# Four graph layers on one core: 22 instead of 23 gathered rows, a third neighbour selected by matmul per half, and a maximum moved to the end of layer 1

## The chip, the cores and the metric

The kernel runs on 1 core of one Trainium2 chip. The metric is the device time of one execution in microseconds (us). Before the change it was 2303.61, 2313.99 and 2313.05 us in three runs, median 2313.05 us. The engines are TensorE (PE; its weight loads PEld), VectorE (DVE), ScalarE (ACT), GpSimd (POOL), and SyncE (SP), which here only issues transfers.

## What is computed

Eight graphs of 1024 nodes with 128 features each, and an adjacency matrix of 1024 x 1024 integers per graph. Each of four layers normalizes the features, clamps them at zero and adds a graph layer's result to them:

```python
h = jnp.maximum(_layernorm(x, axis=-1), 0.0)
x = x + _L0_gnn_ref(adj, h, L0_gnn_W, L0_gnn_b)   # maximum over neighbours
h = jnp.maximum(_layernorm(x, axis=-1), 0.0)
x = x + _L1_gnn_ref(h, adj, L1_gnn_W, L1_gnn_a)   # attention, one head, elu
h = jnp.maximum(_layernorm(x, axis=-1), 0.0)
x = x + _L2_gnn_ref(h, adj, ...)                  # attention, four heads
h = jnp.maximum(_layernorm(x, axis=-1), 0.0)
x = x + _L3_gnn_ref(h, adj, ...)                  # attention, one head
```

The change touches layer 0. It takes the 25 neighbours of lowest number of each node, the maximum of their features, and multiplies features and maximum with a matrix:

```python
scores = jnp.where(mask, pri, neg_inf)          # pri = -arange(N)
vals, idx = jax.lax.top_k(scores, S)            # S = 25
feats = jax.vmap(lambda x, i: x[i])(X, idx)
agg = feats.max(axis=2)
```

## The kernel before

**Two streams.** While graph b goes through layers 1 to 3, the maxima over neighbours of graph b+1 are prepared beside it. One pass is a *turn* (`turn` in each engine's block); there are eight, six of them in a hardware loop. In the last turn no further graph is prepared. A graph's nodes are 8 tiles of 128; tiles 0 to 3 are half 0, tiles 4 to 7 half 1.

**Gathering.** Features of four nodes that follow each other form a quad; a table in DRAM holds, for each quad, the maxima of all 16 subsets. Each node's neighbours become codes, one for each quad that holds any (`make_codes` on TensorE, L1195; `list_sets` on VectorE, L510 on, with the largest codes found eight at a time). The first FIRST = 23 codes of a node (L17) are gathered: `gather` on GpSimd issues 23 indirect DMAs of 128 rows for each tile (L438), into one of three slots. It waits for the tile's list (`index_ready`) and for the slot (`gather_free`): tile t may start once tile t-3 has had its maximum taken. `take_maximum` on VectorE (L547 on) halves the rows twice (L560) and reduces the remaining ones (L564), which frees the slot.

**Selection by matmul.** Neighbours 24 and 25 (NP = S - FIRST = 2) may lie beyond the 23 codes. For each half and each of the two, `pick` on VectorE (L595) compares the neighbours' ranks with one number, which gives a one-hot matrix, `unit` on TensorE (L1214) multiplies the features with it in 24 matmuls of 512 columns, and `fold` on VectorE (L604 for the first of a half, L607 for others) takes the result into `aggT`. NU = 2 NP = 4 units a graph. `join` (L615) brings the gathered maxima of the half in. One-hot matrices lie in two places for each half, used in alternation.

**Where the side work stands.** Each engine's program is one list of instructions. For layers 1 to 3, tables give the side work of each step (layer, i): i = -1 is ahead of the layer, i = 0 and up are the steps at which TensorE sums products of one tile of nodes (8 steps in layers 1 and 3, 16 in layer 2, whose four heads go in two groups). MAXIMA (L103), ONE_HOTS (L104) and UNIT_MAXIMA (L105) say at which step VectorE takes a tile's maximum, picks and folds; within a step the order is lists, folds, picks, maxima (`beside`, L637 on). The second tile's maximum is at (2, 0), that is behind the marking of layer 2's edges.

**The main chain of a layer.** VectorE takes statistics and norms in halves (L459 to L481; the last instruction, L481, gives the shift), ScalarE normalizes (L966), TensorE turns the features (L1227) and multiplies them with the weights (L1335), ScalarE copies (L1046), VectorE adds a bias in layer 2 (L691) and finds the largest score (L694). ScalarE then makes rough edges (L1025), VectorE marks them with the mask (L680 in layer 2, L668 and L671 in layers 1 and 3), and TensorE sums products (L1389, in layer 2 L1397 and L1402). ScalarE scales the sums (L1087), VectorE adds them (L785) and so on to the next norm. Layer 0's own result is added at the turn's start (L845, once for each half).

**Units in the turn.** On TensorE unit 0 follows the turning of layer 2's first half (L1314), unit 1 comes after the largest score is spread in layer 2 (L1353), units 2 and 3 at the same two places in layer 3 (L1319, L1355). In the prologue all units of graph 0 run one after the other (L1469 on). VectorE folds unit 0 at (2, -1), unit 1 before the second head's marks (L759), unit 2 before the last parts of layer 3 (L740), unit 3 at (3, 0).

Of the kernel before, what the change touches and what calls it, by code (L numbers as in the profile page):

```python
# [13 lines left out]
AX = mybir.AxisListType  # L14

S = 25
FIRST = 23  # L17
EPS = 1e-5
SLOPE = 0.2
RSQRT_SEED = 0x5F3759DF  # L20
# [24 lines left out]
def graph_layers(nc, x, adj, w0, b0, w1, a1, w2, b2, a2, w3, a3, out):  # L45
# [11 lines left out]
    SETS = 2 ** QUAD  # L57
    KV = 8 * ((FIRST + 7) // 8)
    SLOTS = 3
    ROWS = SETS * Q  # L60
    RANKED = float(N)
    NP = S - FIRST
    NU = 2 * NP
# [36 lines left out]
    NEAR = {(1, 4): (4, 5), (2, 9): (6, 7), (3, 5): (8, 9)}  # L100
    CODES = {(1, 5): 4, (2, 10): 6, (3, 6): 8}
    LISTS = {(1, 0): 3, (1, 6): 4, (2, -1): 5, (2, 11): 6, (3, -1): 7, (3, 6): 8}
    MAXIMA = {(1, 2): 0, (2, 0): 1, (2, 3): 2, (2, 7): 3, (2, 14): 4, (3, 1): 5, (3, 7): 6}  # L103
    ONE_HOTS = {(1, 5): 0, (2, -1): 1, (2, 10): 2, (2, 12): 3}  # L104
    UNIT_MAXIMA = {(2, -1): 0, (3, 0): 3}  # L105
    HALF_NORMS = ((1, 6), (2, 13))
    EARLY = 2

# [6 lines left out]
    def ahead(b, t, more2):  # L115

        return [(b + 1 + t // T, t % T)] if t < T or more2 else []
# [10 lines left out]
    with ExitStack() as ctx:  # L128
        def sb(name, shape, dt=F32):
            return ctx.enter_context(nc.sbuf_tensor(name, shape, dt))  # L130

        def ps(name, shape, dt=F32):
            return ctx.enter_context(nc.psum_tensor(name, shape, dt))

        def sem(name):
            return ctx.enter_context(nc.semaphore(name))
# [25 lines left out]
        index = sb("index", [P, T // 2, KV], U32)  # L162
        gathered = sb("gathered", [P, SLOTS, FIRST * C])
        agg = sb("agg", [P, T // 2, C])
# [50 lines left out]
        ps_s = ps("ps_s", [P, 2, 512])  # L215
        ps_acc = ps("ps_acc", [P, 2, 512])
# [4 lines left out]

        ps_wa = [ps_s[:, 0, :], ps_acc[:, 0, :], ps_acc[:, 1, :]]

        unit_out = [ps_s[:, 0, :], ps_acc[:, 1, :], ps_s[:, 0, :], ps_s[:, 1, :]]

        def s1_row(k):

# [37 lines left out]
        unit_used = sem("unit_used")  # L265
# [148 lines left out]
        def _(pool):  # L414
# [17 lines left out]
            def gather(b, t, rows):  # L432
# [3 lines left out]
                pool.wait_ge(gather_free, b * T + t + (t < 2))  # L436
                for k in range(FIRST):
                    nc.gpsimd.indirect_dma_start(  # L438
# [16 lines left out]
        def _(dve):  # L455
# [60 lines left out]
            def list_sets(b, t):  # L516
# [3 lines left out]
                if t >= T // 2:  # L520
                    old = t - T // 2
                    of_slot = len(range(old % SLOTS, T, SLOTS))
                    dve.wait_ge(gather_done[old % SLOTS], b * (16 * FIRST * of_slot) + 16 * FIRST * (old // SLOTS + 1))
                dve.wait_ge(codes_ps, n + 1)
# [22 lines left out]
            def take_maximum(b, t):  # L547
# [5 lines left out]
                elif not (isinstance(b, int) and b == 0):  # L553
                    dve.wait_ge(agg_ps, 2 * b)
                dve.wait_ge(gather_done[t % SLOTS], b * (16 * FIRST * of_slot) + 16 * FIRST * (t // SLOTS + 1))
                rows = gathered[:, t % SLOTS, :].rearrange("p (k c) -> p k c", k=FIRST)
# [32 lines left out]
            def pick(b, u):  # L589

                half, k = u // NP, FIRST + u % NP
                dve.wait_ge(rank_kept, 2 * (b * T + 4 * half + 4))
                if u % NP >= 2:
                    dve.wait_ge(unit_ps, b * NU + u - 1)
                nc.vector.tensor_scalar(one_hots[half][:, u % 2, :, :], ranks[:, half, :, :], RANKED - k, None,  # L595
                                        ALU.is_equal).then_inc(one_hot_ready, 1)

            def fold(b, u):

                half = u // NP  # L600
                at = slice(half * 512, (half + 1) * 512)
                dve.wait_ge(unit_ps, b * NU + u + 1)
                if u % NP == 0:
                    ins = nc.vector.tensor_copy(aggT[:, at], unit_out[u])  # L604
                else:
                    dve.wait_ge(unit_used, b * NU + u)
                    ins = nc.vector.tensor_tensor(aggT[:, at], aggT[:, at], unit_out[u], ALU.max)  # L607
                ins.then_inc(unit_used, 1)
# [28 lines left out]
            def beside(b, layer, i, more2):  # L637

                for t in NEAR[layer, i] if (layer, i) in NEAR else []:
                    for at in ahead(b, t, more2):  # L640
                        mark_near(*at)
                for at in ahead(b, LISTS[layer, i], more2) if (layer, i) in LISTS else []:
                    if LISTS[layer, i] == T:
                        next_rows()
                    list_sets(*at)
                if (layer, i) in UNIT_MAXIMA:
                    fold(b + 1, UNIT_MAXIMA[layer, i])
                if (layer, i) in ONE_HOTS:
                    pick(b + 1, ONE_HOTS[layer, i])
                if (layer, i) in MAXIMA:  # L650
                    take_maximum(b + 1, MAXIMA[layer, i])

            def attention(b, layer, more, more2):
# [102 lines left out]
                    mark_edges(0, range(c * TC, (c + 1) * TC))  # L756
                HG = H // GROUPS[layer]
                if more and layer == 2:
                    fold(b + 1, NP - 1)  # L759
                for g in range(1, HG):  # L760
                    mark_edges(g, range(T))

# [406 lines left out]
        def _(pe):  # L1169
# [37 lines left out]
            def unit(b, u):  # L1207

                half = u // NP
                pe.wait_ge(part_ready, b + 1)  # L1210
                pe.wait_ge(one_hot_ready, b * NU + u + 1)
                for j in range(T):
                    for k in range(3):
                        ins = nc.tensor.matmul(unit_out[u], h0_part[:, k, j, :], one_hots[half][:, u % 2, j, :],  # L1214
                                               start=(j == k == 0), stop=(j == T - 1 and k == 2))
                ins.then_inc(unit_ps, 1)
# [74 lines left out]
            def attention(b, layer, more, more2):  # L1291
# [12 lines left out]
                for half in range(int(layer == 1), 2):  # L1304
                    if more and layer == 3 and not half:

                        pe.wait_ge(agg_sb, 2 * b + 3)
                    turn_features(b, layer, half, h, b * (3 * T) + (B + layer - 1) * T)
                    if more and not half:
                        if layer == 2:  # L1310
                            make_codes(b + 1, 5)

                            pe.wait_ge(rank_kept, 2 * (b + 1) * T + 12)
                            unit(b + 1, NP - 2)  # L1314
                        else:
                            make_codes(b + 1, 7)

                            pe.wait_ge(rank_kept, 2 * (b + 2) * T)
                            unit(b + 1, NP)  # L1319
# [17 lines left out]
                for g in range(min(H, 2)):  # L1337
                    if more and g:

                        pe.wait_ge(unit_used, (b + 1) * NU + NP - 1)  # L1340
                    spread_s1(g)
                pe.wait_ge(top_ready, m + 1)
                nc.tensor.transpose(ps_small[0:H, 0:P], top_s2[:, 0:H], ident[:, :]).then_inc(top_turned, 1)
# [6 lines left out]
                if more and layer == 2:  # L1350

                    pe.wait_ge(wh_sb, b * 24 + 16)
                    unit(b + 1, NP - 1)  # L1353
                if more and layer == 3:
                    unit(b + 1, NP + 1)  # L1355
                WJ = 2 * H * D1
                HG = H // GROUPS[layer]
                for i in range(GROUPS[layer] * T):
# [13 lines left out]
                    if i >= 2:  # L1372

                        pe.wait_ge(acc_used, n - 1)
                    if more and layer == 2 and i == 1:
                        pe.wait_ge(unit_used, (b + 1) * NU + NP)
                    acc = ps_acc[:, i % 2, 0:2 * HG * D1]
                    acc_v = acc.rearrange("p (h s d) -> p h s d", h=HG, s=2)
                    for j in range(T):
# [135 lines left out]
```

## Time and profile before

| | us |
|---|---|
| median of three runs | 2313.05 |
| lowest and highest of them | 2303.61, 2313.99 |
| the profiled execution | 2302.79 |
| its span in the trace | 2301.1 |
| VectorE busy | 1588.8 (69%) |
| GpSimd busy | 1584.8 (69%) |
| TensorE busy | 1498.1 (65%) |
| ScalarE busy | 1053.9 (46%) |

The span is the time from the first to the last instruction of the profiled execution. Busy times overlap, so they do not add up to it. No engine is busy throughout: each waits for others at some places, and the views of waits and of instructions in order of time show where. A row of the timeline has the start, the duration, the engine, the line, the operation and what it writes and reads; in brackets stands the idle time of the engine ahead of it and what ended it. Durations of instructions that follow each other overlap a little, so the cost of one in a full engine is the distance between starts.

### The profile page before, as it was taken

To read this page: it belongs to the slowest core of one execution; us is meant where nothing else is said; L and a number is where in the kernel's file an instruction comes from. 1 tells how busy PE (TensorE), PEld (TensorE's weight loads), DVE (VectorE), ACT (ScalarE), POOL (GpSimd) and SP (SyncE) were. 2 spreads that over 40 slices of the span, in tenths; PEclk is the share of its full clock that TensorE was granted. 3 is DMA by queue.
4 is the path that set the end of the run, shared out by engine and by line. 5 is a ranking of instruction groups with operands and counts; after the bars stand their busy time and mean duration, and the time that the engine had idled before them with its cause. 6 is when DMAs were issued, how large, how long until landed. Compare 5 with 4: busy or idle time off the path is not lost.

```text
span 2301.1 us, 50800 instructions
## 1 busy us (share of the span) xinstructions
PE 1498.1 (65%) x19639; PEld 1195.9 (52%) x19669; DVE 1588.8 (69%) x4005; ACT 1053.9 (46%) x2129; POOL 1584.8 (69%) x1486
## 2 busy tenths in 40 slices
PE   1314566875768766875768766875768766873676
PEld 1212344764646644764646644754546644762565
DVE  5345468766787668766787668766787668764664
ACT  2321245544475245543475245543474345533463
POOL 3777777777787777777777777777777777772000
PEclk8556768977788768987789778987788778976787
DMA  5665342244322433234323442134312432231000
GB/s 179 188 203 158 78 95 68 45 78 86 87 49 60 89 95 68 42 79 89 86 48 61 88 96 67 42 79 90 86 47 60 86 94 51 44 63 24 1 3 10
DMA packets 104990, 175.96 MB, mean 76 GB/s; under 512 B 27283, under 2 KB 68885, under 8 KB 102677
## 3 DMA queue, kind: packets, MB, share of 16 engines
q0 software_dynamic: 47104, 96.56, 22.5%
q1 hardware_dynamic: 57620, 75.84, 10.0%
q8 instruction: 169, 2.77, 0.5%
q14 instruction: 97, 0.79, 0.1%
HBM read 147.13 MB, written 25.17 MB: 75 GB/s over the span
## 4 chain that ended last, share of the span: by engine, by line
PE 35%; DVE 31%; issue 13%; ACT 12%; POOL 5%; DMA 3%; SPq 1%; DVEq 0%; ACTq 0%; POOLq 0%
PE ps_acc L1389 10%; ACT edges L1025 5%; POOL gathered L438 5%; PE ps_s L1189 4%; DVE edges L668 3%; PE ps_acc L1335 3%; PE ps_acc L1397 3%; PE ps_x L1299 3%; DVE part L744 2%; DVE edges L680 2%; PE ps_s L1214 2%; DMA adj_in<-in_adj_dram 2%; PE ps_acc L1402 2%; ACT cols L1087 2%; DVE top L531 2%
## 5 line engine op out<-in xcount | busy, mean ns | idle before, releaser
L438 POOL DMA_INDIRECT gathered<-h_table,index x1472 | 1582.3, 1075 | 504.2 <-issue 446.2
L1389 PE MATMUL ps_acc<-part,edges 128*128 128x129 bf16 x6144 | 447.8, 237 | 188.9 <-DVE edges L671 188.9
L1389 PEld LDWEIGHTS ps_acc<-part,edges 128*128 128x128 bf16 x6144 | 406.7, 106 | 222.5 <-DVE edges L671 179.7
L1397 PE MATMUL ps_acc<-part,edges 128*128 128x66 bf16 x6144 | 311.7, 198 | 124.5 <-DVE edges L680 115.1
L1087 ACT ACTIVATE cols<-ps_acc,t_neg 128x33 f32<-128x33 f32 (+1 forms) x384 | 126.9, 337 | 560.4 <-PE ps_acc L1389 385.9
L1397 PEld LDWEIGHTS ps_acc<-part,edges 128*128 128x128 bf16 x6144 | 273.9, 101 | 143.8 <-DVE edges L680 85.4
L1402 PE MATMUL ps_acc<-npart,mask 128*128 128x66 bf16 x3072 | 274.1, 201 | 0.0
L1025 ACT ACTIVATE edges<-ps_x,s_steep 128x1024 bf16<-128x1024 f32 x224 | 235.8, 1118 | 54.5 <-PE ps_x L1299 40.7
L560 DVE TENSOR_TENSOR gathered<-gathered 128x1408 f32<-128x1408 f32 (+1 forms) x128 | 164.8, 1288 | 28.3 <-DMA gathered<-h_table,index 26.1
L966 ACT ACTIVATE h<-xc,shift,rstd 128x128 f32<-128x128 f32 x192 | 79.0, 483 | 225.6 <-DVE shift L481 225.1
L1402 PEld LDWEIGHTS ps_acc<-npart,mask 128*128 128x128 bf16 x3072 | 171.0, 101 | 0.0
L680 DVE TENSOR_TENSOR edges<-edges,mask 128x1024 bf16<-128x1024 bf16 x224 | 143.4, 687 | 32.3 <-ACT edges L1025 26.5
L1214 PE MATMUL ps_s<-edges,h_part 128*128 128x512 bf16 x553 | 141.0, 417 | 16.4 <-DVE edges L595 12.2
L1189 PE MATMUL ps_s<-near,minus_one 128*128 128x256 bf16 x700 | 116.5, 302 | 47.1 <-ACT ranks L998 47.1
L785 DVE TENSOR_TENSOR cols<-cols 128x258 f32<-128x258 f32 (+1 forms) x128 | 46.1, 360 | 144.0 <-ACT cols L1087 121.9
L1025 ACT ACTIVATE edges<-ps_s,s_steep 128x1024 bf16<-128x1024 f32 x128 | 137.7, 1208 | 0.0
L1227 PE MATMUL ps_x<-ident,h 128*128 128x128 f32 x256 | 66.7, 335 | 104.5 <-ACT h L966 101.3
L1087 ACT ACTIVATE cols<-ps_acc,t_pos 128x33 f32<-128x33 f32 (+1 forms) x384 | 126.5, 336 | 0.0
L983 ACT ACTIVATE near<-ps_mask 128x1024 bf16<-128x1024 bf16 x64 | 66.0, 1031 | 120.0 <-PE ps_mask L1177 114.0
L1189 PEld LDWEIGHTS ps_s<-near,minus_one 128*128 128x128 bf16 x700 | 74.0, 108 | 62.9 <-issue 49.1
L1214 PEld LDWEIGHTS ps_s<-edges,h_part 128*128 128x128 bf16 x576 | 59.2, 106 | 90.2 <-issue 38.1
L1227 PEld LDWEIGHTS ps_x<-ident,h 128*128 128x128 f32 x256 | 35.5, 151 | 132.5 <-ACT h L966 92.4
(155 smaller groups left out, 2582.5 us busy)
## 6 DMA issues: line engine op xcount, KB each, us to landing
adj_in<-in_adj_dram SPq DMA_DIRECT2D x64, 512.0 KB
gathered<-h_table,index POOLq DMA_INDIRECT x1472
h_table<-edges SPq DMA_DIRECT2D x16, 1024.0 KB, 6.4
edges<-in_x_dram SPq DMA_DIRECT2D x8, 512.0 KB, 7.7
h_plain<-edges SPq DMA_DIRECT2D x32, 128.0 KB, 7.2
x_next<-h_plain SPq DMA_DIRECT2D x8, 512.0 KB, 4.1
h<-h_plain SPq DMA_DIRECT2D x8, 512.0 KB, 4.3
x_next<-in_x_dram SPq DMA_DIRECT2D x8, 512.0 KB
```

What stands on the lines that cost most here:

```text
L438: nc.gpsimd.indirect_dma_start(out=gathered[:, t % SLOTS, k * C:(k + 1) * C], out_offset=None, in_=rows, in_offset=bass.IndirectOffsetOnAx ...
L560: step(nc.vector.tensor_tensor(rows[:, 0:pairs, :], rows[:, 0:pairs, :], rows[:, left - pairs:left, :], ALU.max))
L680: ins = nc.vector.tensor_tensor(edges[:, g, t, :], edges[:, g, t, :], mask[:, t, :], ALU.min)
L966: nc.scalar.activation(dst[:, t, :], src[:, t, :], ACT.Relu, bias=shift[:, k, t:t + 1], scale=rstd[:, k, t:t + 1]).then_inc(h_ready, 1)
L1025: nc.scalar.activation(edges[:, g, t, :], s1_row(k).rearrange("p a n -> p (a n)"), ACT.Relu, bias=s2_steep[:, at:at + 1], scale=STEEP).the ...
L1087: ins = nc.scalar.activation(halves[:, i % 4, s, g * D1:(g + 1) * D1], acc[:, g, s, :], ACT.Copy, scale=e[:, at:at + 1])
L1189: ins = nc.tensor.matmul(dst[:, r % 2, j % 2 * 2 * P:(j % 2 + 1) * 2 * P].rearrange("p (t n) -> p t n", t=2), minus_one[:, 0:1].to_broadca ...
L1214: ins = nc.tensor.matmul(unit_out[u], h0_part[:, k, j, :], one_hots[half][:, u % 2, j, :], start=(j == k == 0), stop=(j == T - 1 and k == 2))
L1227: ins = nc.tensor.transpose(ps_x[:, half, t % 4 * P:(t % 4 + 1) * P], src[:, t, :], ident[:, :])
L1389: ins = nc.tensor.matmul(acc[:, side * D1:(side + 1) * D1], edges[:, 2 * side, j, t * P:(t + 1) * P], part[:, k, at:at + D1], start=(j == ...
L1397: nc.tensor.matmul(acc[:, g * 2 * D1:(g + 1) * 2 * D1], edges[:, g0 + g, j, t * P:(t + 1) * P], part[:, k, at:at + 2 * D1], start=(j == g ...
L1402: ins = nc.tensor.matmul(acc_v[:, :, 1, :], mask[:, j, t * P:(t + 1) * P], npart[:, k, at:at + HG * D1].rearrange("p (h d) -> p h d", h=HG ...
```

## The change

FIRST becomes 22, so NP becomes 3 and NU 6: each tile is gathered in 22 indirect DMAs, and each half has three picks, units and folds. Units are now numbered 0 to 2 for half 0 and 3 to 5 for half 1. In layer 2 TensorE runs units 1 and 2 at the place where unit 1 stood, and VectorE folds both before the second head's marks; the second pick and the third are made at (2, -1). In layer 3, unit 3 takes the place of the old unit 2, unit 4 that of the old unit 3, and unit 5 follows it after a wait for the fold of unit 3; it is picked at (3, -1) and folded at (3, 1). All three stand ahead of the sums. The second tile's maximum moves from (2, 0) to (1, 7), the last step of layer 1. Steps 0 and 1 of layer 2 each wait for the fold that frees their bank.

```diff
-FIRST = 23
+FIRST = 22
...
-    MAXIMA = {(1, 2): 0, (2, 0): 1, (2, 3): 2, (2, 7): 3, (2, 14): 4, (3, 1): 5, (3, 7): 6}
-    ONE_HOTS = {(1, 5): 0, (2, -1): 1, (2, 10): 2, (2, 12): 3}
-    UNIT_MAXIMA = {(2, -1): 0, (3, 0): 3}
+    MAXIMA = {(1, 2): 0, (1, 7): 1, (2, 3): 2, (2, 7): 3, (2, 14): 4, (3, 1): 5, (3, 7): 6}
+    ONE_HOTS = {(1, 5): (0,), (2, -1): (1, 2), (2, 10): (3,), (2, 12): (4,), (3, -1): (5,)}
+    UNIT_MAXIMA = {(2, -1): 0, (3, 0): 4, (3, 1): 5}
...
-        unit_out = [ps_s[:, 0, :], ps_acc[:, 1, :], ps_s[:, 0, :], ps_s[:, 1, :]]
+        unit_out = [ps_s[:, 0, :], ps_acc[:, 0, :], ps_acc[:, 1, :], ps_s[:, 0, :], ps_s[:, 1, :], ps_s[:, 0, :]]
...
-                if (layer, i) in ONE_HOTS:
-                    pick(b + 1, ONE_HOTS[layer, i])
+                for u in ONE_HOTS[layer, i] if (layer, i) in ONE_HOTS else []:
+                    pick(b + 1, u)
...
                 if more and layer == 2:
-                    fold(b + 1, NP - 1)
+                    fold(b + 1, 1)
+                    fold(b + 1, 2)
...
                             pe.wait_ge(rank_kept, 2 * (b + 1) * T + 12)
-                            unit(b + 1, NP - 2)
+                            unit(b + 1, 0)
...
-                        pe.wait_ge(unit_used, (b + 1) * NU + NP - 1)
+                        pe.wait_ge(unit_used, (b + 1) * NU + (1 if layer == 2 else 0))
...
                     pe.wait_ge(wh_sb, b * 24 + 16)
-                    unit(b + 1, NP - 1)
+                    unit(b + 1, 1)
+                    unit(b + 1, 2)
                 if more and layer == 3:
-                    unit(b + 1, NP + 1)
+                    unit(b + 1, 4)
+
+                    pe.wait_ge(unit_used, (b + 1) * NU + 4)
+                    unit(b + 1, 5)
...
-                    if more and layer == 2 and i == 1:
-                        pe.wait_ge(unit_used, (b + 1) * NU + NP)
+                    if more and layer == 2 and i < 2:
+                        pe.wait_ge(unit_used, (b + 1) * NU + 2 + i)
```

## Rows read from the trace of the kernel before

**Rows 1.** The page, costliest groups: busy, mean ns of one, idle before and its releaser

```profile
L438 POOL DMA_INDIRECT gathered<-h_table,index x1472 | 1582.3, 1075 | 504.2 <-issue 446.2
```

**Rows 2.** Waits of the whole span: us in total, times, longest us

```profile
DVE gathered L560 <- DMA gathered<-h_table,index: 26.1, 3, 13.2
...
POOL gathered L438 <- DVE agg L564: 24.8, 6, 7.0
```

**Rows 3.** Waits in the stretch from 2070 to 2115 us, start of the last turn

```profile
DVE gathered L560 <- DMA gathered<-h_table,index: 11.0, 1, 11.0
```

**Rows 4.** Timeline, VectorE: first sums (L845) and joins (L615) of turns 0 and 4

```profile
266.17 0.69 DVE L845 SCALAR_TENSOR_TENSOR xc<-ps_s,x_next 128x512 f32<-128x512 f32 x1 [0.22 <-issue]
...
289.43 0.69 DVE L615 TENSOR_TENSOR aggT<-aggT,ps_x 128x512 f32<-128x512 f32 x1 [1.28 <-PE ps_x L1241]
...
1314.62 0.69 DVE L845 SCALAR_TENSOR_TENSOR xc<-ps_s,x_next 128x512 f32<-128x512 f32 x1 [3.90 <-issue]
...
1327.60 0.69 DVE L615 TENSOR_TENSOR aggT<-aggT,ps_x 128x512 f32<-128x512 f32 x1 [4.34 <-PE ps_x L1241]
...
1575.79 0.69 DVE L845 SCALAR_TENSOR_TENSOR xc<-ps_s,x_next 128x512 f32<-128x512 f32 x1 [5.69 <-issue]
```

**Rows 5.** Timeline, VectorE, layer 2 of turn 4: fold, second tile's maximum, marks

```profile
1433.69 0.68 DVE L607 TENSOR_TENSOR aggT<-aggT,ps_acc 128x512 f32<-128x512 f32 x1
...
1439.14 2.60 DVE L560 TENSOR_TENSOR gathered<-gathered 128x1408 f32<-128x1408 f32 x2
...
1443.22 1.28 DVE L680 TENSOR_TENSOR edges<-edges,mask 128x1024 bf16<-128x1024 bf16 x2
...
1449.65 0.69 DVE L680 TENSOR_TENSOR edges<-edges,mask 128x1024 bf16<-128x1024 bf16 x1 [2.32 <-ACT edges L1025]
```

**Rows 6.** Timeline, VectorE, end of layer 1 and start of layer 2 in turn 4

```profile
1389.50 0.44 DVE L785 TENSOR_TENSOR cols<-cols 128x258 f32<-128x258 f32 x1 [2.37 <-ACT cols L1087]
...
1398.97 0.43 DVE L785 TENSOR_TENSOR cols<-cols 128x258 f32<-128x258 f32 x1
...
1405.69 0.16 DVE L481 SCALAR_TENSOR_TENSOR shift<-meanvar,rstd 128x4 f32<-128x4 f32 x1
...
1409.95 1.22 DVE L595 TENSOR_SCALAR edges<-ranks 128x4096 bf16<-128x4096 f16 x1
1411.65 1.33 DVE L691 TENSOR_TENSOR wh<-wh,b_all 128x1120 f32<-128x1120 f32 x1 [0.48 <-ACT wh L1046]
```

**Rows 7.** Timeline, VectorE, start of layer 3 in turn 4

```profile
1501.58 0.16 DVE L481 SCALAR_TENSOR_TENSOR shift<-meanvar,rstd 128x4 f32<-128x4 f32 x1
...
1508.39 0.17 DVE L694 TENSOR_REDUCE top_s<-wh 128x1 f32<-128x8 f32 x1 [3.12 <-ACT wh L1046]
...
1517.45 0.68 DVE L604 COPY aggT<-ps_s 128x512 f32<-128x512 f32 x1
```

**Rows 8.** Timeline, TensorE: units in the prologue and in layer 2 of turn 4

```profile
224.81 10.52 PE L1214 MATMUL ps_s<-edges,h_part 128*128 128x512 bf16 x47
...
1400.07 7.36 PE L1214 MATMUL ps_s<-edges,h_part 128*128 128x512 bf16 x23 [0.51 <-issue]
...
1416.00 5.13 PE L1214 MATMUL ps_acc<-edges,h_part 128*128 128x512 bf16 x23 [0.16 <-issue]
...
1435.03 0.52 PE L1397 MATMUL ps_acc<-part,edges 128*128 128x66 bf16 x6 [13.45 <-DVE edges L680]
```

**Rows 9.** Timeline, TensorE, layer 3 of turn 4: last products of step 0, steps 1 and 2

```profile
1531.11 0.83 PE L1389 MATMUL ps_acc<-part,edges 128*128 128x129 bf16 x6 [0.50 <-DVE edges L671]
...
1532.59 3.74 PE L1389 MATMUL ps_acc<-part,edges 128*128 128x129 bf16 x48
...
1536.60 2.93 PE L1389 MATMUL ps_acc<-part,edges 128*128 128x129 bf16 x48
```

**Rows 10.** Stretches, TensorE: length, busy (instructions), granted clock, DMA share, GB/s

```profile
1519.00:1525.00 6.00, 2.85 (x22) 0.64 0.20 52
1525.00:1532.00 7.00, 3.87 (x32) 0.50 0.39 120
```

## The prediction

> **What bounds the kernel now.** I read the page's costliest groups first. GpSimd's gathers are the largest group of all, and at 1.08 us each with 0.30 us of issue between them they look like the pace of the kernel [rows 1]. The waits say otherwise. Over the whole run GpSimd waited 24.8 us for a maximum that would free a slot of gathered rows, and VectorE waited for gathers only 3 times, 26.1 us in all, 13.2 us the longest [rows 2]. One of the three, 11.0 us, lies at the start of the last turn [rows 3]. One turn of the loop takes 1575.79 - 1314.62 = 261.2 us from its first sum to the next [rows 4]; 184 gathers of 1.38 us take 254. So gathering runs just ahead of the rest, with about 7 us to spare in a turn, as its longest wait of 7.0 us shows [rows 2], and only the first and the last batch feel it. What sets a turn is the zigzag of VectorE, ScalarE and TensorE through the three layers. A removed gather is therefore worth nothing by itself inside a turn, and an added instruction costs what its place in that zigzag makes of it. The timeline of VectorE, place by place, is the view to read next.
>
> **The change part by part.** All steps are worked in the turn that starts at 1314.62 us; seven turns (all but the last) carry them.
>
> *Gathers, 23 to 22 rows.* 8 fewer a turn, 8 x 1.38 = 11.0 us less of GpSimd, 88 us over the eight batches. In a turn this hides behind the chain: cost and gain 0. In take_maximum the second halving shrinks from 768 to 640 columns. Two halvings of 1408 and 768 columns take 2.60 us [rows 5], 1.2 ns a column, so 0.15 us less each; seven of eight maxima a turn stand beside other work, the one at (2, 14) is followed at once by VectorE's own next step: -0.15 us a turn.
>
> *Second maximum from (2, 0) to (1, 7).* At its new place VectorE is the chain. From the sum at 1389.50, the last for which it waited, to the layer's shift at 1405.69 it goes without a wait; the pair of step 7 is taken up at 1398.97 with no idle time ahead of it [rows 6]. So the whole maximum lands in front of the norm of the second half, on which ScalarE's norms, the turned features and layer 2 hang. Its price is the stretch from 1439.14 to 1443.22 less the smaller halving: 4.08 - 0.15 = 3.9 us. At its old place nothing hangs on it: behind it VectorE has marks and a sum whose inputs are ScalarE's, and at 1449.65, 6.4 us after its end, VectorE stands 2.32 us waiting for ScalarE's rough edges [rows 5]. Taking it away there lengthens such waits: gain 0. GpSimd is freed for the fifth tile 40 us earlier, which takes its wait of [rows 2] away; nobody waits behind that. Sum: +3.9 us.
>
> *Third selection of half 0, picked at (2, -1).* Before, VectorE makes one pick at 1409.95 and then waits 0.48 us for TensorE's and ScalarE's features at 1411.65 [rows 6]. A second pick of 1.13 us (start to start of such a row, 1.22 us its duration) eats the 0.48 and adds 0.65. The other branch, from shift to features, took 1411.65 - 1405.69 = 5.96 us here and 1508.39 - 1501.58 = 6.81 us in layer 3, where TensorE had stood idle before it [rows 6, 7]. Since the maximum now opens such a gap after the first unit, that branch may grow by up to 0.85 us. The two are side by side, so the later counts: 0.65 to 0.85, I take 0.7.
>
> *Its matmuls and its fold.* The 24 matmuls of unit 1 run in 5.13 us from 1416.00, and TensorE then waits 13.45 us until edges are marked at 1435.03 [rows 8]. Unit 2 goes into this gap: 5.2 us at full clock, 7.4 at the mixed one of unit 0 [rows 8], 10 at half clock throughout; even 10 fits. Queued behind it on TensorE is one turning of a mask, which ScalarE copies only after eight rough edges of this layer, so nothing waits. If the gap were gone, 5.2 us would be on the path. VectorE's fold of unit 1 at 1433.69, 0.59 us to its follower, stands right ahead of the marks for which TensorE waits [rows 5, 8]. The second fold goes beside it, unhidden: +0.6 us.
>
> *Third selection of half 1.* The pick at (3, -1) falls into the 3.12 us that VectorE waits before 1508.39 [rows 7], 1.13 us: hidden; it needs unit 3, which like its predecessor ends some 6 us before. Unit 5 waits for the fold of unit 3 (1517.45 + 0.68), so it runs from 1518.1 to 1523.3. Behind it are queued the mask's turning and the products of step 0, of which the last waits anyway for VectorE's last edge at 1531.11 [rows 9]; the products left over by then take under 3 us, so 5 us are free: 0. Its fold at (3, 1) goes ahead of a maximum, after which VectorE waits for ScalarE: 0.
>
> Per turn: 3.9 + 0.7 + 0.6 - 0.15 = 5.05 us; seven turns, **+35.4 us**.
>
> *Prologue.* There the units run back to back on TensorE (47 matmuls in 10.52 us) and everything that follows hangs on them: two more cost +10.4 us [rows 8]. In return the 13.2 us wait in turn 0 shrinks. In a normal turn the join comes 1327.60 - 1314.62 = 12.98 us after the first sum, held by TensorE's ranks; in turn 0 it came at 289.43, 23.26 us after 266.17, so gathering cost 10.3 us there, not 13.2 [rows 2, 4]. With 8 gathers fewer the rows are there at about 273, the first sum 10.4 us later at 276.6, and the join at 289.6: **+0.1 us**. It would be lost time if the gathers came still later.
>
> *Last turn.* The wait of 11.0 us [rows 3] follows from the fifth tile's gate at (2, 0) with four tiles of gathers behind it (4 x 23 x 1.38 = 127 us). The gate is 40 us earlier and the tiles are shorter: gone, **-11.0 us**.
>
> Sum: 35.4 + 0.1 - 11.0 = +24.5 us. The profiled execution took 2302.8 us (span 2301.1), so it becomes 2327.3; it lies 10.3 us under the median of the runs, 2313.05, and by the same difference the median becomes 2337.6.
>
> **A rule against the trace.** After unit 4 TensorE's granted clock is 0.64 of full speed in 1519 to 1525 us and 0.50, the 1.2 GHz level, in 1525 to 1532, while it is 55% busy with products that arrive edge by edge; 48 products then take 3.74 us against 2.93 of the same in rows at full clock [rows 9, 10]. The Trainium skill, "TensorE: Matmul & The Clock Gate", on the HAM clock gate, says that throttled is the default and that activity releases it. By that rule unit 5, which fills 5 us of this stretch, would keep the clock up and give time back. Against it, the row shows the clock low in spite of 55%, and unit 5 ends 8 us before step 1.
>
> **The rivals.**
> (a) *Forecast*, 2337.6. Its range by the bounds: per turn 4.2 (maximum partly overlapped, clock gained) to 6.5 us, the ends of the two one-off terms -12 and -8: +17 to +38.
> (b) *Clock kept by the extra units.* What the trace shows at both levels: 3.74 - 2.93 = 0.8 us a turn for the products of step 1, 5.7 in all: 2332. For: idle TensorE there. Against: [rows 10].
> (c) *The moved maximum hides.* If the product pairs or unit 0 held layer 2's start rather than VectorE, 3.9 of the 5.05 go: 24.5 - 27 = -3, 2310. Unit 0 ends at 1407.4 [rows 8], 1.7 us after the shift, which is the most it can cover. Against: no idle time in [rows 6].
> (d) *Gathering paces the turns*, the other side. Place: the gate of each turn's last maximum; price 11.0 us a turn less the 5.05 that stay, 5.95 x 7 = 42 us, with the same two one-off terms of -11: 2260. It decides if VectorE's waits for gathers recur each turn; for it stand GpSimd's 254 of 261 us, against it the count of 3 waits [rows 2].
> (e) *A second unit is not hidden*: units 1 and 2 late for the fold, or unit 5 for step 1. It begins when they take over 17 us together, or unit 5 over 13; priced at one unit of 5.2 us a turn: +36, 2374.
> (f) *The change doesn't do what it says*: maximum and picks could wait on slots in another order than written. The slots alternate and picks wait for the unit two before, so I see no such wait.
>
> **How the numbers follow.** (a) 0.66, (b) 0.11, (c) 0.11, (d) 0.05, (e) 0.06, (f) 0.01. About 0.5%, 11.6 us, is what a measurement of this kernel can tell from no change: below 2301.5 faster, above 2324.6 slower. Slower: 0.93 of (a), all of (b), (e): 0.79. Same: (c) and the rest of (a): 0.15. Faster: (d) and a sliver: 0.06. The range takes (a) with its bounds, (b), and half of (c): 2314 to 2354.
>
> **What would show it.** In the changed profile: no wait of GpSimd for the maximum at the fifth tile, and idle GpSimd time of some 20 us a turn; the stretch between the two shifts of layer 1's end 3.9 us longer; the features' bias sum 6.6 to 6.8 us after the shift; two folds in a row before the marks without a wait; unit 5 inside TensorE's gap; no wait for gathers at the start of the last turn. A turn 5 us longer than before confirms the sum. The prediction is wrong if turns keep their length (c), or grow shorter (d).

## The result

The changed kernel took 2335.13 us (median of 4 runs, 2329.87 to 2339.23) against 2310.68 us for the one before (4 runs): ratio 1.0109, 95% interval 1.0074 to 1.0144. The whole interval lies above 1: slower, as forecast (2337.6). The profiled execution has a span of 2327.7 us, 26.6 more than before.

The page of the changed kernel, costliest groups: fewer gathers, and more matmuls of 512 columns for the selections.

```profile
L438 POOL DMA_INDIRECT gathered<-h_table,index x1408 | 1511.3, 1073 | 587.8 <-issue 424.8
...
L1215 PE MATMUL ps_s<-edges,h_part 128*128 128x512 bf16 x768 | 199.0, 423 | 26.7 <-DVE aggT L604 14.9
```

Its waits, to be read against [rows 2]:

```profile
DVE gathered L560 <- DMA gathered<-h_table,index: 4.6, 1, 4.6
...
POOL gathered L438 <- DVE agg L564: 128.9, 12, 12.8
```

VectorE waits for gathers once instead of three times, and GpSimd now waits 128.9 us for slots instead of 24.8. What the change took from gathering has become idle time of GpSimd: its waits now stand ahead of the first and the sixth tile of a batch, and the one ahead of the fifth is gone, as forecast. The wait at the start of the last turn [rows 3] is gone too.

VectorE at the end of layer 1 and in layer 2 of turn 4 (timeline; start, duration, engine, line), to be read against [rows 5] and [rows 6]:

```profile
1408.33 0.44 DVE L786 TENSOR_TENSOR cols<-cols 128x258 f32<-128x258 f32 x1 [2.38 <-ACT cols L1088]
...
1417.78 2.48 DVE L560 TENSOR_TENSOR gathered<-gathered 128x1408 f32<-128x1408 f32 x2
...
1421.67 0.42 DVE L786 TENSOR_TENSOR cols<-cols 128x258 f32<-128x258 f32 x1
...
1428.66 0.16 DVE L481 SCALAR_TENSOR_TENSOR shift<-meanvar,rstd 128x4 f32<-128x4 f32 x1
...
1432.92 2.35 DVE L595 TENSOR_SCALAR edges<-ranks 128x4096 bf16<-128x4096 f16 x2
1435.39 1.32 DVE L691 TENSOR_TENSOR wh<-wh,b_all 128x1120 f32<-128x1120 f32 x1
...
1457.43 1.47 DVE L607 TENSOR_TENSOR aggT<-aggT,ps_acc 128x512 f32<-128x512 f32 x2
1458.82 5.03 DVE L680 TENSOR_TENSOR edges<-edges,mask 128x1024 bf16<-128x1024 bf16 x8
```

From the last waited-for sum to the shift it is 1428.66 - 1408.33 = 20.33 us, before 16.19: 4.14 more, with the maximum's 1421.67 - 1417.78 = 3.89 us in the middle and no idle time ahead of it or of the pair behind it. Two picks end just as the bias sum starts, and two folds take 1458.82 - 1457.43 = 1.39 us to the first mark instead of the 0.59 of one.

TensorE in the same stretch (timeline), against [rows 8]:

```profile
1418.33 7.87 PE L1215 MATMUL ps_s<-edges,h_part 128*128 128x512 bf16 x24
1429.40 1.63 PE L1228 MATMUL ps_x<-ident,h 128*128 128x128 f32 x4 [3.20 <-ACT h L967]
1430.83 4.21 PE L1336 MATMUL ps_acc<-wr,hT 128*128 128x140 f32 x16
...
1439.51 10.53 PE L1215 MATMUL ps_acc<-edges,h_part 128*128 128x512 bf16 x48
...
1459.56 0.51 PE L1402 MATMUL ps_acc<-part,edges 128*128 128x66 bf16 x6 [9.07 <-DVE edges L680]
```

Units 1 and 2 run in 10.53 us and leave 9.07 us of the gap: hidden. But between unit 0 and the turning of the features stand 3.20 us of idle TensorE that were not there before, and the sixteen feature matmuls behind it (L1336) take 4.21 us. Turn 4 is one of two milder turns; in turn 3, behind the same gap, they take 4.85 us:

```profile
1163.18 1.63 PE L1228 MATMUL ps_x<-ident,h 128*128 128x128 f32 x4 [3.21 <-ACT h L967]
1164.60 4.85 PE L1336 MATMUL ps_acc<-wr,hT 128*128 128x140 f32 x16
```

Where a turn's time went, in the means of turns 1 to 5 (each stretch from starts of VectorE's instructions in the timelines; "features" is the bias sum L691, a "pair" the sum L785). The columns are the kernel before, the changed one, and three of the experiments below. In every kernel the last stretch of turn 5, the last one of the loop, is only 4.9 us, so the sums lie below the turns given further on.

| stretch, us | before | changed | maximum back | maximum alone | gap filled |
|---|---|---|---|---|---|
| turn's first sum to first pair of layer 1 | 57.80 | 59.10 | 57.25 | 58.77 | 58.88 |
| to its last pair | 25.95 | 29.83 | 25.96 | 29.96 | 29.83 |
| to the shift | 6.73 | 6.99 | 6.72 | 6.82 | 7.00 |
| to layer 2's features | 5.96 | 7.11 | 6.54 | 7.40 | 6.53 |
| to its first pair | 32.98 | 34.50 | 34.13 | 33.87 | 33.99 |
| to its last pair | 52.17 | 51.21 | 50.88 | 51.22 | 50.80 |
| to layer 3's largest score | 11.66 | 11.91 | 11.94 | 11.83 | 11.90 |
| to its last pair | 57.05 | 56.42 | 56.15 | 57.50 | 56.09 |
| to the next turn | 8.16 | 7.22 | 8.76 | 7.35 | 7.19 |
| sum | 258.5 | 264.3 | 258.3 | 264.7 | 262.2 |

### The profile page after: what moved, and what is told of

The parts are those of the page before. It is cut to its first block, busy times and chain, and to the rows that moved or that the text cites. A ratio compares the mean times of both kernels' runs of the same rounds, so it can differ in the third digit from the quotient of the medians.

```text
span 2327.7 us, 51650 instructions
## 1 busy us (share of the span) xinstructions
PE 1598.6 (69%) x20053; PEld 1232.7 (53%) x20053; DVE 1615.7 (69%) x4037; ACT 1058.7 (45%) x2129; POOL 1513.8 (65%) x1422
## 4 chain that ended last, share of the span: by engine, by line
PE 35%; DVE 33%; ACT 12%; issue 12%; POOL 5%; DMA 2%; SPq 1%; DVEq 0%; ACTq 0%; POOLq 0%
PE ps_acc L1394 11%; ACT edges L1026 6%; POOL gathered L438 5%; PE ps_acc L1336 4%; PE ps_s L1190 4%; DVE edges L668 4%; PE ps_acc L1402 4%; PE ps_x L1300 3%; DVE part L744 3%; DVE edges L680 2%; DVE gathered L560 2%; ACT cols L1088 2%; PE ps_acc L1407 2%; DVE edges L682 2%; DVE stats L459 2%
## 5 line engine op out<-in xcount | busy, mean ns | idle before, releaser
L438 POOL DMA_INDIRECT gathered<-h_table,index x1408 | 1511.3, 1073 | 587.8 <-issue 424.8
L1394 PE MATMUL ps_acc<-part,edges 128*128 128x129 bf16 x6144 | 423.5, 231 | 147.9 <-DVE edges L671 147.9
L1394 PEld LDWEIGHTS ps_acc<-part,edges 128*128 128x128 bf16 x6144 | 391.4, 103 | 172.2 <-DVE edges L671 135.6
L1402 PEld LDWEIGHTS ps_acc<-part,edges 128*128 128x128 bf16 x6144 | 271.7, 101 | 110.2 <-DVE edges L680 59.8
L1215 PE MATMUL ps_s<-edges,h_part 128*128 128x512 bf16 x768 | 199.0, 423 | 26.7 <-DVE aggT L604 14.9
L560 DVE TENSOR_TENSOR gathered<-gathered 128x1408 f32<-128x1408 f32 (+1 forms) x128 | 156.4, 1222 | 6.8 <-DMA gathered<-h_table,index 4.6
L1228 PE MATMUL ps_x<-ident,h 128*128 128x128 f32 x256 | 72.6, 347 | 126.4 <-ACT h L967 122.4
L1215 PEld LDWEIGHTS ps_s<-edges,h_part 128*128 128x128 bf16 x768 | 79.7, 107 | 136.4 <-issue 65.4
L1336 PE MATMUL ps_acc<-wr,hT 128*128 128x131 f32 (+1 forms) x384 | 112.6, 456 | 4.2 <-ACT wh L1047 3.8
```

Of the source, the lines that this page charges most:

```text
L438: nc.gpsimd.indirect_dma_start(out=gathered[:, t % SLOTS, k * C:(k + 1) * C], out_offset=None, in_=rows, in_offset=bass.IndirectOffsetOnAx ...
L560: step(nc.vector.tensor_tensor(rows[:, 0:pairs, :], rows[:, 0:pairs, :], rows[:, left - pairs:left, :], ALU.max))
L1228: ins = nc.tensor.transpose(ps_x[:, half, t % 4 * P:(t % 4 + 1) * P], src[:, t, :], ident[:, :])
L1336: nc.tensor.matmul(o, hT[:, t * P:(t + 1) * P], wr[layer][:, :], start=True, stop=True)\
L1394: ins = nc.tensor.matmul(acc[:, side * D1:(side + 1) * D1], edges[:, 2 * side, j, t * P:(t + 1) * P], part[:, k, at:at + D1], start=(j == ...
L1402: nc.tensor.matmul(acc[:, g * 2 * D1:(g + 1) * 2 * D1], edges[:, g0 + g, j, t * P:(t + 1) * P], part[:, k, at:at + 2 * D1], start=(j == g ...
```

## The experiments

Ratios are to the kernel before, timed beside it. "Turn" is the mean, over turns 1 to 4, of the distance from a turn's second sum (L845) to the next turn's in the profile: 259.4 us before, 264.6 in the changed kernel.

**The second maximum back at its old place.** Edit to the changed kernel:

```diff
-    MAXIMA = {(1, 2): 0, (1, 7): 1, (2, 3): 2, ...
+    MAXIMA = {(1, 2): 0, (2, 0): 1, (2, 3): 2, ...
```

> The changed kernel with the second tile's maximum back at (2, 0); the third selections stay. If that maximum lies whole on the chain at (1, 7), as the prediction had it, a turn loses 3.9 to 4.6 us, seven turns 27 to 32, and some 4 us of the last turn's wait for gathers come back (the gate is at (2, 0) again, with 4 x 22 x 1.38 = 121 us of gathers behind it instead of 127): 2335 - 29 + 4 = 2310, ratio to the kernel before 1.000, and GpSimd's wait at the fifth tile grows to some 18 us. If the maximum was hidden at (1, 7) and the units are the cost, the time stays near 2335, ratio 1.010. If it hurts at (2, 0) as much as at (1, 7), also 1.010.

Measured 2299.79 us, ratio 0.9958 (0.9944 to 0.9971), turn 259.3. The maximum's place is worth 35 us, more than the 27 to 32 expected, and all the third selections together cost a turn nothing. GpSimd's longest wait is 15.6 us (18 expected), and VectorE's wait at the last turn returns with 8.3 us where 4 were expected. The third selections as the cause are ruled out.

**The maximum moved, nothing else.** Edit to the kernel before:

```diff
-    MAXIMA = {(1, 2): 0, (2, 0): 1, (2, 3): 2, ...
+    MAXIMA = {(1, 2): 0, (1, 7): 1, (2, 3): 2, ...
```

> The kernel before with nothing but the second tile's maximum moved to (1, 7). The prediction's terms: seven times 3.9 to 4.3 us, less the 11.0 us of the last turn's wait, which the earlier gate removes: +16 to +19 us, ratio 1.007 to 1.008, and no wait for gathers at the start of the last turn, while the 13.2 us wait in turn 0 stays. If the maximum is hidden at (1, 7): -11 us, 0.995. If gathering paces the turns, the earlier gate should make turns shorter: below 0.99.

Measured 2338.52 us, ratio 1.0126 (1.0110 to 1.0142), turn 265.3: 5.9 us a turn. The wait at the last turn is gone, as said, so the seven turns paid about 39 us and not 27. In the table its own stretch has grown by 4.0; another 1.4 stand between shift and features and 0.9 in the stretch after that. TensorE's granted clock while it computes the features (stretches: length, busy, clock, DMA share, GB/s), in the kernel before:

```profile
1407.00:1412.00 5.00, 4.54 (x25) 1.00 0.34 50
```

and in this kernel, same place:

```profile
1435.50:1440.50 5.00, 5.00 (x17) 0.50 0.15 41
```

Full clock before; the lower of its two levels, 1.2 GHz, after the maximum has opened the gap. The changed kernel has 0.53 there in turn 3 and 0.66 in turn 4:

```profile
1163.77:1168.77 5.00, 4.94 (x17) 0.53 0.16 43
...
1430.00:1435.00 5.00, 4.81 (x20) 0.66 0.17 44
```

This tells its turns apart: in turns 1 and 4 the features come 6.7 us after the shift and the turn takes 263.2 and 263.1 us; in turns 2 and 3 they come 7.4 us after it, and the turn takes 265.9 and 266.2 us.

**The gap filled.** Edit to the changed kernel, the maximum staying at (1, 7); unit 0's own matmuls write over these:

```diff
-            def unit(b, u):
+            def unit(b, u, early=0):
...
                 pe.wait_ge(one_hot_ready, b * NU + u + 1)
+                for _ in range(early):
+                    nc.tensor.matmul(unit_out[u], h0_part[:, 0, 0, :], one_hots[half][:, u % 2, 0, :],
+                                     start=True, stop=True)
...
-                            unit(b + 1, 0)
+                            unit(b + 1, 0, early=12)
```

> The changed kernel as it is, the maximum at (1, 7), with 12 more matmuls ahead of unit 0's own 24, written over by them: they fill TensorE's 3.2 us gap between unit 0 and the turning of layer 2's second half, and nothing waits for them. Theory clock: the maximum at (1, 7) costs 5.8 us a turn instead of its own 3.9 because TensorE falls to 1.2 GHz in the gap that it opens, just ahead of layer 2's features; with the gap filled the features' bias comes 6.5 us after the shift instead of 7.1, layer 2's start gains about 1 us more, 1 to 1.6 us a turn, 7 to 11 us in all: ratio 1.006 to 1.008. Theory VectorE alone: nothing changes, 1.011.

Measured 2312.58 us (11 runs), ratio 1.0014 (1.0004 to 1.0024), turn 262.8: better than the 1.006 to 1.008 expected. Twelve matmuls whose results are thrown away save 22 us. Timeline of TensorE:

```profile
1409.49 4.88 PE L1214 MATMUL ps_s<-edges,h_part 128*128 128x512 bf16 x11 [0.34 <-issue]
1414.18 5.36 PE L1218 MATMUL ps_s<-edges,h_part 128*128 128x512 bf16 x24
1420.18 1.48 PE L1231 MATMUL ps_x<-ident,h 128*128 128x128 f32 x4 [0.63 <-ACT h L967]
```

and its stretch of the features:

```profile
1420.00:1425.00 5.00, 4.10 (x21) 1.00 0.20 52
```

The gap is 0.63 us, the clock is full, and the features come 6.53 us after the shift, as with the maximum away. The clock is shown to be part of the maximum's price. In the profiles the seven turns are 20.9 us shorter, well over twice what the two stretches in question explain (7 x 1.1 us). Most of it falls in the turns that had the low clock longer: turns 2 and 3 go from 266 to 262.8 us, turns 1 and 4 only from 263 to 262.8, and turn 0 gives 5.0. By what path a turn loses 3 us where its features lose 0.6 is not shown.

**22 rows and nothing in their place.** Edit to the kernel before; it leaves the 25th neighbour out of the maximum:

```diff
-S = 25
-FIRST = 23
+S = 24
+FIRST = 22
```

> The kernel before with S = 24 and FIRST = 22: 22 gathers a tile, still two selections a half; the 25th neighbour is left out of the maximum, so this shows what 8 gathers less a turn are worth with nothing put in their place. If gathers only bind the first and last batch: about -10 us at turn 0 (the part of the 13.2 us wait that was on the path), -6 to -11 at the last turn, -1 from shorter maxima: -17 to -22 us, ratio 0.991 to 0.993, the turns in between no shorter than 259 us. If gathering paces the turns: 11 us off each turn, -88 us, 0.962.

Measured 2291.15 us, ratio 0.9918 (0.9905 to 0.9931), -19 us, turn 259.4. As expected if gathers bind only the first and the last batch: 64 gathers fewer make no inner turn shorter, while the second sum of turn 0 comes 7.5 us earlier and the last turn's wait shrinks by 6.6 us. The rival that gathering paces the turns is ruled out.

**GpSimd made slower.** Edit to the kernel before:

```diff
+                pool.wait_ge(spare_set, 16 * (b * T + t))
+                for k in range(16):
+                    nc.gpsimd.memset(spare[:, k:k + 1], 0.0).then_inc(spare_set, 1)
                 for k in range(FIRST):
```

> The kernel before with 16 small memsets on GpSimd ahead of each tile's gathers, into a tile that nobody reads: 0.1 to 0.2 us each by a guess, 13 to 26 us a turn. The prediction gave GpSimd 7 us to spare in a turn. So a turn should grow by the added time less 7, 6 to 19 us: 1.02 to 1.06, with waits of VectorE for gathers in each turn. If gathering has far more room than 7 us (a wait of the slots' rule that is taken up elsewhere), the time stays at 1.00; if gathering already paces the turns, they grow by all of it.

Measured 2313.85 us, ratio 1.0019 (1.0005 to 1.0033), turn 259.3. The dose was smaller than guessed. Its groups on GpSimd (busy, mean ns, idle before) say how large:

```profile
L441 POOL MEMSET spare<- 128x1 f32 x1024 | 35.6, 118 | 35.9 <-DMA h_table<-edges 32.3 <-issue 3.6
```

35.6 us in 64 tiles, 4.5 us a turn, less than the 7 that the prediction gave. Turns are untouched, GpSimd has no wait for a slot left at all, and VectorE's for gathers grew from 26.1 to 30.7 us. That fits a room of 7 us, and shows at least 4.5; the point at which gathering would decide was not reached. (The 7 us were taken from turn 4, the longest inner one with 261.2 us from first sum to first sum; by the mean turn of 259.4 us it is some 5.)

**The maximum where VectorE waits.** In the kernel before, VectorE stands idle ahead of layer 1's step 3 (timeline of turn 4):

```profile
1382.51 0.43 DVE L785 TENSOR_TENSOR cols<-cols 128x258 f32<-128x258 f32 x1 [3.65 <-ACT cols L1087]
```

Edit to the changed kernel; the second experiment changes the same entry in the one before:

```diff
-    MAXIMA = {(1, 2): 0, (1, 7): 1, (2, 3): 2, ...
+    MAXIMA = {(1, 2): 0, (1, 3): 1, (2, 3): 2, ...
```

> The changed kernel with the second tile's maximum at (1, 3), where VectorE waited 3.65 us for ScalarE before the pair of step 3; that tile's gathers are done long before. If idle time of VectorE hides it, all of its 3.9 us and the clock lost behind it at the start of layer 2 go: 2335 - 7 x 4.4 = 2304, ratio 0.997. If VectorE is the chain there too (the next step's sum comes late and so do the picks at (1, 5)), the ratio stays near 1.010. If its price was not the maximum but the gap that it opens for TensorE's clock, the result lies between, near 1.003.

> The kernel before, 23 gathered rows and two selections, with the second tile's maximum at (1, 3). If, as in the changed kernel with it there, idle time of VectorE hides it, the turns stay at 259 us and only the last turn's wait for gathers goes, since the fifth tile's gate opens early: -8 to -11 us, ratio 0.996. It may stand where that tile's gathers end only just in time (with 23 rows they are some 6 us later than with 22): then VectorE waits for them at (1, 3) and the ratio is 1.00 or above. If 22 rows are needed for the gain that the changed kernel showed with the maximum there (0.993), this stays clearly above 0.997.

Measured with 22 rows 2294.58 us, ratio 0.9931 (0.9918 to 0.9943), turn 259.5: 1.7% under the changed kernel (2294.58 against 2335.13 us). With 23 rows 2304.13 us (11 runs), 0.9986 (0.9976 to 0.9997), turn 259.5. The latter is less than expected: in turn 0 VectorE waits 5.15 us at (1, 3) for that tile's gathers, the stretch to layer 1's last pair takes 32.7 us there instead of 25.9, and the turn 5.5 us more. With 22 rows turn 0 pays nearly as much (a wait of 2.54 us, 31.4 us for the stretch, and 5.4 us more for the turn than with the maximum at (2, 0)); the expectation that the gathers are done long before held from turn 1 on.

**The second fold behind the marks.** Edit to the changed kernel with the maximum at (1, 3):

```diff
-    UNIT_MAXIMA = {(2, -1): 0, (3, 0): 4, (3, 1): 5}
+    UNIT_MAXIMA = {(2, -1): 0, (2, 0): 2, (3, 0): 4, (3, 1): 5}
...
                     fold(b + 1, 1)
-                    fold(b + 1, 2)
```

> The changed kernel with the maximum at (1, 3) and with the fold of unit 2 at (2, 0), behind the marks of layer 2's edges instead of ahead of them; it has to be there only before step 1. If the second fold stands on the chain with its 0.8 us (start of the first fold to the first mark: 1.39 us with two, 0.59 with one), seven turns save 5 us: 2289, ratio 0.991. If something else holds those marks or the sums behind them (ScalarE's rough edges), it stays at 0.993.

Measured 2292.36 us, ratio 0.9933 (0.9919 to 0.9948), turn 259.3. A miss: the stretch from features to first pair did get shorter, from 34.25 to 32.92 us, so the second fold does stand on the way to the first pair, but what it saved came back elsewhere: 1.3 us gained in that stretch and 0.3 ahead of layer 3's largest score, and 0.6 lost in the rest of layer 2, 0.6 in the sums of layer 3 and 0.2 at the start of the turn.

**Work for TensorE in layer 3, alone.** Two edits to the kernel before: 24 more matmuls ahead of unit 3; or 24 behind it and behind a wait, which is the one shown:

```diff
                 if more and layer == 3:
                     unit(b + 1, NP + 1)
+                    pe.wait_ge(unit_used, (b + 1) * NU + NP + 1)
+                    for _ in range(24):
+                        nc.tensor.matmul(unit_out[2], h0_part[:, 0, 0, :], one_hots[1][:, 0, 0, :],
+                                         start=True, stop=True)
```

> The kernel before with 24 more matmuls ahead of unit 3 of layer 3, written over by it: TensorE's load of the third selection at that place, without its pick, its fold and the gathers. Theory clock: they keep the clock at 2.4 GHz into the sums of layer 3, where the changed kernel has 3.4 us at 1.2 GHz and the one before 13.7 us; 0.8 us a turn, -6 us, ratio 0.997 to 0.998. The prediction's view, that the clock is low there whatever unit 5 does: no change, 1.000. If the added work holds up the mask's turning or the first products: slower.

> The kernel before with 24 more matmuls behind unit 3 of layer 3, but only after the fold of unit 2, as the change places unit 5 (they write a bank that nobody reads). The same 24 matmuls without that wait changed nothing (1.000): the clock then still fell before step 1. If their place is what counts, the stretch from layer 3's largest score to its pair of step 7 shortens by 0.8 us a turn, as in the kernels with the third selection (56.2 instead of 57.0), and TensorE's stretch at 1.2 GHz in it by some 10 us. Whether the time follows is open: additive theory 0.998; if turns settle at 259.4 us whatever a stage saves, as they did with 22 rows and two picks, and with the late fold, 1.000.

Measured 2307.50 us, 1.0003 (0.9992 to 1.0015), turn 259.4, and 2309.35 us, 1.0003 (0.9991 to 1.0014), turn 259.7. Neither gains, though both hold the clock up for longer ahead of step 1. The second kernel's stretches that answer to [rows 10], then its rows that answer to [rows 9]:

```profile
1523.30:1529.30 6.00, 6.00 (x48) 1.00 0.20 49
1529.30:1536.30 7.00, 2.85 (x36) 0.93 0.40 118
```

```profile
1536.18 1.06 PE L1177 MATMUL ps_mask<-ident_bf,adj_bf 128*128 128x128 bf16 x8
1537.03 3.72 PE L1393 MATMUL ps_acc<-part,edges 128*128 128x129 bf16 x48
```

The clock is full where it was 0.64 and 0.50, but falls just in time for step 1, whose products take 3.72 us as before. In the changed kernel, with the same work at nearly the same place, it is the other way round:

```profile
1542.50:1548.50 6.00, 6.00 (x20) 0.72 0.27 49
1548.50:1555.50 7.00, 4.58 (x58) 1.00 0.42 122
```

```profile
1542.50 7.04 PE L1215 MATMUL ps_s<-edges,h_part 128*128 128x512 bf16 x24 [2.14 <-DVE aggT L604]
...
1556.15 2.94 PE L1394 MATMUL ps_acc<-part,edges 128*128 128x129 bf16 x48
```

There unit 5 itself meets the low clock (7.04 us, where unit 4 just ahead of it took 5.35) and step 1 the full one (2.94).

**More on the chain, in two doses.** Edit to the changed kernel with the maximum at (1, 3); the second kernel has `range(7)` in its place:

```diff
                 if more and layer == 2:
+                    for k in range(3):
+                        step(nc.vector.tensor_copy(codes[:, :], mask[:, k, 0:Q]))
+                        step.settle()
                     fold(b + 1, 1)
```

> The changed kernel with the maximum at (1, 3) (0.993, turns of 259.4 us), with three copies of 256 columns more on VectorE ahead of the fold of unit 1 in layer 2, into a tile that nobody reads then: 0.5 us each, 1.4 us a turn on the chain. Additive theory: +9.8 us, 0.997. Theory of given-back time (the clock's low stretches shift and absorb it, as they absorbed the late fold's gain): turns stay near 259.4, 0.993 to 0.994.

> The same with seven copies, 3.3 us a turn on the chain. Additive theory: +23 us, 1.003. Theory of given-back time: 1.4 us can be absorbed, 3.3 can't: turns go to some 262.8 us, as those with the filled gap have, +24 us, 1.003; the two theories then differ only at three copies.

A copy took 0.29 us, so the doses are 0.9 and 2.1 us a turn. Measured 2293.59 us, 0.9936 (0.9916 to 0.9956), turn 259.4, and 2317.83 us (12 runs), 1.0040 (1.0028 to 1.0052), turn 262.75. The turns show no cost of the first dose; by the intervals of the times up to 6 us, the whole of the dose, can't be excluded. The second costs 24 us where 2.1 x 7 = 15 were put in. In the first, the stretch from features to first pair grew from 34.25 to 34.91 us and the sums behind gave 0.5 back.

## Why the prediction came out, and where its steps did not

The time was right (2337.6 forecast, 2335.1 measured), and so were the sign, the decisive part (the moved maximum) and the term of the last turn. That the sum came so close is luck: the seven turns cost 42.0 us and not 35.4, and the start gave 6.1 us where 0.1 was to be paid. Inside a turn two more misses cancelled in part: the maximum cost 1.3 to 2.0 us more than its term, and the third selections, priced at 1.3, cost nothing.

- *Gathers hidden in a turn, gain 0.* Shown, from both sides: 8 fewer a turn leave turns at 259.4, and so do 4.5 us more.
- *The maximum at (1, 7), 3.9 us a turn.* The mechanism holds: 3.89 us in a VectorE without idle time, and with the maximum back at (2, 0) the turn is as before. The size was wrong: 5.2 to 5.9 us a turn. The step that failed is the one that gave the gap after unit 0 at most 0.85 us on one branch of layer 2. Shift to features alone grew by 1.44 us with the maximum alone, whose granted clock there was 0.50; layer 3, from which the bound was taken, had 0.72 of full speed in its like stretch (1502 to 1508 us), so part of its matmuls ran at full clock. The next stretch paid another 0.9 us.
- *The third pick, 0.7.* Shift to features is 0.58 us longer with the maximum away, a little under the 0.65 to 0.85 that were given. Nearly right as the price of its stretch, but see the next point.
- *The second fold, 0.6.* Its own price is 0.80 us (1.39 less 0.59), mis-sized by 0.2. But the step that failed is the adding up: with the maximum back the stretches of layer 2's start cost 1.7 us and the sums behind them in layers 2 and 3 give 2.2 back. A turn with three selections takes as long as one with two.
- *Unit 5 and its fold, 0.* Hidden, although unit 5 took 7.04 us and not 5.2: it ended 6.6 us before step 1. So rival (e) did not come about.
- *Prologue, +0.1.* Two units more did cost what was said: from the first unit's start to the last one's end it is 33.3 us instead of 22.7. Of half 1 alone, 72 matmuls take 15.70 us where [rows 8] has 47 in 10.52:

```profile
225.12 15.70 PE L1215 MATMUL ps_s<-edges,h_part 128*128 128x512 bf16 x72
...
279.49 2.48 DVE L560 TENSOR_TENSOR gathered<-gathered 128x1408 f32<-128x1408 f32 x2 [4.59 <-DMA gathered<-h_table,index]
```

  But the first pick started at 206.1 us instead of 210.6, so that the first sum came at 270.3 us and not at 276.6. The rows were there at 279.5 us and not at 273: 8 gathers fewer brought them 4.6 us earlier and not 11. VectorE waited 4.59 us for them, and the second sum of turn 0 came at 286.2 us, 6.1 us earlier than before. The first pick starts between 206 and 215 us from kernel to kernel without an order in it. In six other kernels with 22 rows and three picks the second sum is at 286 to 291, in six with 23 rows at 292 to 296: some 5 us are the change's. Where the first sum did come at 276 us, as forecast (second fold behind the marks; seven copies), there was no wait for gathers, and the second sum came at 290.7 and 290.3 us, 1.6 to 2.0 earlier than before.
- *Last turn, -11.0.* First to second sum of the last turn: 24.0 before, 12.6 after, -11.4. Right.
- *A rule against the trace.* I gave small odds, against [rows 10], to the rival that unit 5 keeps the clock up. In the changed kernel the stretches that answer to [rows 10] have 0.72 and 1.00, step 1 takes 2.94 us instead of 3.74, and layer 3's sums are 0.6 us shorter (0.9 with the maximum back). As the price of that stretch 0.8 us was right, and the chance given was too small. The Trainium skill, "TensorE: Matmul & The Clock Gate", on the HAM clock gate, says that activity releases the throttle; the trace agrees. That a turn gets shorter by it is not shown: with 24 matmuls in layer 3 of the kernel before, the clock rose from 0.64 and 0.50 to 1.00 and 0.93, the low stretch came to lie on step 1 and the turn stayed as it was.

Together, in the profiles: seven turns cost 42.0 us (35.4 forecast), the start -6.1 (+0.1), the last wait -11.4 (-11.0); the rest of the last turn, where nothing was edited, 2.1 us more. That is 26.6, the difference of the spans.

## What to carry to other kernels

Price a moved instruction by the idle time of its engine at the new place, and look at what the gap that it opens does to another engine's clock: here 3.9 us of VectorE in the wrong place cost 5 to 6 us, and at a place four steps earlier, where VectorE had waited 3.65 us, nothing in all turns but the first. Before work is taken off an engine that looks like the bottleneck, count who waits for it: GpSimd was busy 69% of the time and issued with hardly a pause, and 64 gathers less of it brought 19 us. In a loop that zigzags between engines, a saving or a cost of about 1 us a turn can vanish from the turn's length (the late fold's 1.3 us, the three copies' 0.9), so judge such edits by the length of a turn and not by their own stretch.

## What the runs showed that I had not expected

The turns come close to few lengths. Ten kernels, with 22 and 23 rows, two and three picks, the maximum at (2, 0) or (1, 3), the fold early or late, GpSimd slowed, three copies more, or 24 matmuls more, have turns of 259.3 to 259.7 us in the mean; the two next have 262.8 (gap filled; seven copies). In the changed kernel turns of 263 and 266 us alternate, and the longer ones are those whose features meet the low clock longer. The maximum alone does not fit so well: its turns take 264.3 to 266.2 us. TensorE's low stretches lie at other places from one kernel to the next, and what one stretch of a turn gains another one loses. That this clock is what holds the turns to those lengths is argued from these rows and not shown: no run here holds the clock and changes the chain.
